# Rotation tables as columns of x, norm weights spread in DRAM, and first-pass weights in pieces

**Profiler page.** The page is one execution under the profiler, slowest core; times in us unless marked ns, Lnnn a source line. Parts: engine busy times, 40 slices in busy tenths (PEclk is TensorE's granted clock), DMA queues, the critical chain, the costliest instruction groups (busy, mean ns, idle before and its releaser), DMA issues. The chain is left out here.

```text
span 3809.5 us, 59028 instructions; the slowest of 8 cores (3786.1 to 3809.5 us)
## 1 busy us (share of the span) xinstructions
PE 3387.2 (89%) x19348; PEld 1636.4 (43%) x19348; DVE 1005.3 (26%) x2090; ACT 1593.7 (42%) x3386; POOL 297.8 (8%) x576
## 2 busy tenths in 40 slices
PE   1999996798999998978999999946799999999888
PEld 0544443344444444444444444423344444444333
DVE  0777884233221111113111110101431111110000
ACT  0755444766666665656666666620000000000000
POOL 0100000000000000010000000001000000000000
PEclk8999997598999999989999999977899999999998
DMA  9422213284666667784666666767534444444553
GB/s 172 139 71 89 74 47 79 92 158 96 114 115 114 106 111 137 133 199 105 111 108 112 106 107 120 140 153 182 150 54 77 77 77 76 78 70 82 110 118 78
DMA packets 118143, 412.73 MB, mean 108 GB/s; under 512 B 13664, under 2 KB 26592, under 8 KB 106848
## 3 DMA queue, kind: packets, MB, share of 16 engines
q0 software_dynamic: 67968, 271.78, 42.9%
q1 hardware_dynamic: 49888, 137.17, 11.3%
HBM read 613.54 MB, written 50.33 MB: 174 GB/s over the span
## 5 line engine op out<-in xcount | busy, mean ns | idle before, releaser
L982 ACT ACTIVATE tsb<-pb 128x512 f32<-128x512 f32 x1088 | 649.7, 597 | 624.6 <-PE pb L1064 610.6
L992 ACT ACTIVATE esb<-tsb 128x512 bf16<-128x512 f32 x1088 | 677.4, 623 | 16.1 <-DVE tsb L1013 16.1
L1080 PE MATMUL pb<-vt,esb 128*128 128x129 bf16 x4352 | 435.8, 228 | 77.6 <-ACT esb L992 46.7
L1080 PEld LDWEIGHTS pb<-vt,esb 128*128 128x128 bf16 x4352 | 298.9, 100 | 434.0 <-issue 361.1
L1064 PE MATMUL pb<-qb,kf 128*128 128x512 bf16 x1088 | 435.9, 404 | 16.0 <-DVE vsb L1043 8.1
L456 PE MATMUL pb<-wqb,lnT 128*128 128x512 bf16 x1024 | 231.5, 379 | 0.0
L1013 DVE TENSOR_TENSOR tsb<-tsb,cmsk 128x512 f32<-128x512 f32 x128 | 87.9, 689 | 402.7 <-ACT tsb L982 384.1
L456 PE MATMUL pb<-wkb,lnT 128*128 128x512 bf16 x512 | 120.3, 390 | 66.3 <-ACT lnT L325 66.3
L332 ACT ACTIVATE junk<-pb 128x128 bf16<-128x128 f32 x384 | 100.9, 278 | 162.2 <-PE pb L456 161.7
L1064 PEld LDWEIGHTS pb<-qb,kf 128*128 128x128 bf16 x1088 | 111.3, 102 | 132.5 <-issue 23.0
L648 ACT ACTIVATE tg0e<-pb 128x512 f32<-128x512 f32 x43 | 25.7, 597 | 304.2 <-PE pb L855 304.2
(11 more groups left out here) (319 smaller groups left out, 4625.1 us busy)
## 6 DMA issues: line engine op xcount, KB each, us to landing
xb<-xp SPq DMA_DIRECT2D x32, 1024.0 KB, 5.8
ring3m<-wgu POOLq DMA_DIRECT2D x36, 544.0 KB, 6.3
ring4m<-wgu POOLq DMA_DIRECT2D x34, 544.0 KB, 6.4
ring0m<-wgu POOLq DMA_DIRECT2D x34, 544.0 KB, 6.4
ring1m<-wgu POOLq DMA_DIRECT2D x34, 544.0 KB, 6.2
ring2m<-wgu POOLq DMA_DIRECT2D x34, 544.0 KB, 6.4
ring1m<-wd POOLq DMA_DIRECT2D x18, 512.0 KB, 6.4
ring2m<-wd POOLq DMA_DIRECT2D x18, 512.0 KB, 6.2
```

What stands on the lines that cost most here:

```text
L982: a.activation(tsb[n % 3][:], pb[SBK[n % 2]][:, 0:512], ACT.Tanh, scale=SCALE_IN).then_inc(tnh, 1)
L992: a.activation(esb[n % 6][:], tsb[n % 3][:], ACT.Exp, scale=50.0).then_inc(ex, 1)
L1080: y = t.matmul(pb[PVB[h // 2]][:, (h % 2) * 130:(h % 2) * 130 + 129], esb[n % 6][:, h * 128:(h + 1) * 128], vt[:, kc * 520 + g * 130:kc * ...
```

**Old kernel.**

- time, three runs: 4108.3, 3804.1, 3811.1 us; median 3811.1 us
- the profiled execution: 3811.06 us
- its span on the slowest core (core 7): 3809.5 us (cores: 3786.1 to 3809.5 us)
- mean granted TensorE clock of that core: 0.939 of full speed
- busy: TensorE / ScalarE / VectorE / GpSimd: 89% / 42% / 26% / 8% of the span
- DMA queues: GpSimd's (casting, weights) / the others' hardware queue: 271.78 MB / 137.17 MB
- first pass on the slowest core: about the first 600 us

**Task.**

```python
x = x + attn(layernorm(x))
x = x + ffn(layernorm(x))

def attn(x):                                  # head size D = 128
    q = (x @ Wq.T).reshape(b, t, H, D)
    k = (x @ Wk.T).reshape(b, t, G, D)
    v = (x @ Wv.T).reshape(b, t, G, D)
    cos, sin = _rotary_tables(t, D)           # 64 + 64 columns for each token
    q = _apply_rope(_rmsnorm(q, q_norm_w), cos, sin)
    k = _apply_rope(_rmsnorm(k, k_norm_w), cos, sin)
    att = softmax(50 * tanh(causal(q @ k.T / sqrt(D)) / 50))
    return (att @ v) @ Wo.T + bo

def _apply_rope(x, c, s):
    return concat([x1 * c + x2 * s, -x1 * s + x2 * c])
```

**Patch.**

- `xp` gets 128 more columns, which hold the cos and sin of each token. The separate array `cs`, its loads, its buffers `csb` and its semaphores go; each load of x brings 128 x 2176 float32 in place of 128 x 2048.
- The two norm weights, before two vectors of 128 that a load spread over the partitions, come from an array of 128 x 256 that the host has filled. Their loads stand between the x of tile 0 and that of tile 1, before they stood behind the x of tile 1.
- The two small constants are issued ahead of the x of tile 0.
- The weights of K and V come in four pieces of 2048 columns each, and tile 0's product waits for a piece at a time. Each of the four weights of Q also comes in four pieces, two of which are issued after each of the first eight rotation tables, where before all four were issued at the start.

```diff
--- before.py
+++ after.py
@@ -157,13 +157,11 @@
     def din(name, shape, dt=F32):
         return nc.dram_tensor(name, shape, dt, kind="ExternalInput").ap()
 
-    xp = din("xp", [T, C])
-    cs = din("cs", [T, 128])
+    xp = din("xp", [T, C + 128])
     wk = din("wk", [128, CC * 512])
     wv = din("wv", [128, CC * 512])
     wq = din("wq", [G, 128, CC * 512])
-    qnw = din("qnw", [128])
-    knw = din("knw", [128])
+    nws_in = din("nws_in", [128, 256])
     bo = din("bo", [C])
     ebias = din("ebias", [8])
     wo = din("wo", [4, 4, 128, 2048])
@@ -211,10 +209,9 @@
                 wkb = sb(sA, "wkb", [128, CC * 512], BF16)
                 wvb = sb(sA, "wvb", [128, CC * 512], BF16)
                 wqb = [sb(sA, f"wqb{g}", [128, CC * 512], BF16) for g in range(G)]
-                xb = [sb(sA, f"xb{i}", [128, C], F32) for i in range(2)]
+                xb = [sb(sA, f"xb{i}", [128, C + 128], F32) for i in range(2)]
                 lnb = sb(sA, "lnb", [128, C], BF16)
                 lnT = [sb(sA, f"lnT{i}", [128, C], BF16) for i in range(2)]
-                csb = [sb(sA, f"csb{i}", [128, 128], F32) for i in range(2)]
                 rtab = [sb(sA, f"rtab{i}", [128, 512], F32) for i in range(2)]
                 nwr = sb(sA, "nwr", [128, 512], F32)
                 rt1 = sb(sA, "rt1", [128, 512], F32)
@@ -244,9 +241,9 @@
                 OWNS = [sum(p % 2 == 0 for p in ORD[:i]) for i in range(NT + 1)]
 
                 res = sem("a_const"); nwl = sem("a_normw"); nws = sem("a_normw_neg")
-                lwk = sem("a_wk"); lwv = sem("a_wv"); lwq = [sem(f"a_wq{g}") for g in range(G)]
+                lwk = [sem(f"a_wk{i}") for i in range(4)]; lwv = [sem(f"a_wv{i}") for i in range(4)]
+                lwq = [sem(f"a_wq{g}") for g in range(G)]
                 ldx = [sem("a_x0"), sem("a_x1")]
-                ldc = [sem("a_cs0"), sem("a_cs1")]
                 tbk = sem("a_tab"); var = sem("a_var"); lsd = sem("a_lnsd"); nbz = sem("a_nbias")
                 aap = sem("a_apply"); tr = sem("a_tr"); lcp = sem("a_trcopy")
                 umm = sem("a_unit"); vmm = sem("a_v"); vcp = sem("a_vcopy"); vone = sem("a_vone")
@@ -256,19 +253,17 @@
                 with nc.Block() as blk:
                     @blk.sync
                     def _(s):
-                        s.dma_start(xb[0][:], xp[ORD[0] * 128:(ORD[0] + 1) * 128, :]).then_inc(ldx[0], 16)
                         s.dma_start(idb[:], idb_in).then_inc(res, 16)
                         s.dma_start(cvr[:], cvals[None, :].broadcast_to([128, 2])).then_inc(res, 16)
-                        s.dma_start(xb[1][:], xp[ORD[1] * 128:(ORD[1] + 1) * 128, :]).then_inc(ldx[1], 16)
-                        s.dma_start(nwr[:, 0:128], knw[None, :].broadcast_to([128, 128])).then_inc(nwl, 16)
-                        s.dma_start(nwr[:, 256:384], qnw[None, :].broadcast_to([128, 128])).then_inc(nwl, 16)
                         for i, p in enumerate(ORD):
                             if i >= 2:
                                 s.wait_ge(tbk, i - 1)
-                            s.dma_start(csb[i % 2][:], cs[p * 128:(p + 1) * 128, :]).then_inc(ldc[i % 2], 16)
-                            if i >= 2:
                                 s.wait_ge(aap, i - 1)
-                                s.dma_start(xb[i % 2][:], xp[p * 128:(p + 1) * 128, :]).then_inc(ldx[i % 2], 16)
+                            s.dma_start(xb[i % 2][:], xp[p * 128:(p + 1) * 128, :]).then_inc(ldx[i % 2], 16)
+                            if i == 0:
+                                for k in range(2):
+                                    s.dma_start(nwr[:, k * 256:k * 256 + 128],
+                                                nws_in[:, k * 128:(k + 1) * 128]).then_inc(nwl, 16)
                             if i >= 4 and ORD[i - 4] % 2 == 0:
                                 s.wait_ge(xtc, U0[i - 3])
                                 s.dma_start(qT[ORD[i - 4] // 2], qout[:]).then_inc(qst, 16)
@@ -280,17 +275,21 @@
 
                     @blk.gpsimd
                     def _(p):
-                        p.dma_start(wkb[:], wk).then_inc(lwk, 16)
-                        p.dma_start(wvb[:], wv).then_inc(lwv, 16)
-                        for g in range(G):
-                            p.dma_start(wqb[g][:], wq[g]).then_inc(lwq[g], 16)
+                        def piece(dst, src, k, done):
+                            p.dma_start(dst[:, k * 2048:(k + 1) * 2048],
+                                        src[:, k * 2048:(k + 1) * 2048]).then_inc(done, 16)
+
+                        for k in range(4):
+                            piece(wkb, wk, k, lwk[k])
+                        for k in range(4):
+                            piece(wvb, wv, k, lwv[k])
                         p.wait_ge(nwl, 32)
                         for o in (0, 256):
                             p.tensor_scalar_mul(nwr[:, o + 128:o + 192], nwr[:, o:o + 64], -1.0)
                             p.tensor_copy(nwr[:, o + 192:o + 256], nwr[:, o + 64:o + 128]).then_inc(nws, 1)
                         p.wait_ge(nws, 2)
                         for i in range(NT):
-                            p.wait_ge(ldc[i % 2], 16 * (i // 2 + 1))
+                            p.wait_ge(ldx[i % 2], 16 * (i // 2 + 1))
                             if i >= 2:
                                 p.wait_ge(rdn, U0[i - 1])
                             for k in range(2 if ORD[i] % 2 == 0 else 1):
@@ -299,9 +298,12 @@
                                     y = p.tensor_tensor(
                                         rtab[i % 2][:, o:o + 128].rearrange("p (a z) -> p a z", a=2),
                                         nwr[:, o:o + 128].rearrange("p (a z) -> p a z", a=2),
-                                        csb[i % 2][:, x * 64:(x + 1) * 64].unsqueeze(1)
+                                        xb[i % 2][:, C + x * 64:C + (x + 1) * 64].unsqueeze(1)
                                         .broadcast_to([128, 2, 64]), op=ALU.mult)
                             y.then_inc(tbk, 1)
+                            if i < 8:
+                                for k in (2 * i, 2 * i + 1):
+                                    piece(wqb[k // 4], wq[k // 4], k % 4, lwq[k // 4])
 
                     @blk.scalar
                     def _(a):
@@ -316,7 +318,7 @@
                             if i:
                                 a.wait_ge(tr, 2 * i)
                             o = (i % 2) * 8
-                            a.activation(lnb[:], xb[i % 2][:], ACT.Identity, bias=lst[:, o + 4:o + 5],
+                            a.activation(lnb[:], xb[i % 2][:, 0:C], ACT.Identity, bias=lst[:, o + 4:o + 5],
                                          scale=lst[:, o + 3:o + 4]).then_inc(aap, 1)
 
                         def ln_copies(i):
@@ -448,11 +450,13 @@
                                                     lnb[:, c * 128:(c + 1) * 128], idb[:])
                                 y.then_inc(tr, 1)
 
-                        def unit_mm(u, w):
+                        def unit_mm(u, w, parts=None):
                             if u >= 3:
                                 t.wait_ge(rdn, u - 2)
                             i = UNITS[u][0]
                             for c in range(CC):
+                                if parts and c % 4 == 0:
+                                    t.wait_ge(parts[c // 4], 16)
                                 y = t.matmul(pb[3 + u % 3][:, 0:512], lnT[i % 2][:, c * 128:(c + 1) * 128],
                                              w[:, c * 512:(c + 1) * 512], start=(c == 0), stop=(c == CC - 1))
                             y.then_inc(umm, 1)
@@ -471,25 +475,23 @@
                         for i in range(NT):
                             u = U0[i]
                             t.wait_ge(lcp, 2 * (i + 1))
-                            if i == 0:
-                                t.wait_ge(lwk, 16)
-                            unit_mm(u, wkb)
+                            unit_mm(u, wkb, lwk if i == 0 else None)
                             if i + 1 < NT:
                                 ln_tr(i + 1)
                             if u >= 2:
                                 unit_tr(u - 2)
-                            if i == 0:
-                                t.wait_ge(lwv, 16)
-                            else:
+                            if i:
                                 t.wait_ge(vcp, i)
                             for c in range(CC):
+                                if i == 0 and c % 4 == 0:
+                                    t.wait_ge(lwv[c // 4], 16)
                                 y = t.matmul(pb[2][:, 0:512], lnT[i % 2][:, c * 128:(c + 1) * 128],
                                              wvb[:, c * 512:(c + 1) * 512], start=(c == 0), stop=(c == CC - 1))
                             y.then_inc(vmm, 1)
                             for u in range(U0[i] + 1, U0[i + 1]):
                                 g = UNITS[u][1]
                                 if OWNS[i] == 0:
```

(14 more changed lines are left out.)

**Forecast.** The prediction took small loads to bound the first pass's opening, then bytes as the new limit. It summed 3811 - 50 + 3 = 3764 us, put the likeliest at 3762 us, and gave a range of 3738 to 3795.

**Effect.** Change in run time: -0.9%.

The kernel took 3776.21 us in the profiled execution, against 3811.06 us before. In some runs of either kernel the cores of a die ran longer at a lower granted clock (with these, the medians of ten runs each are 4051.23 us before and 3785.87 us after), and over the others the ratio is 0.991, with a 95% interval of 0.9878 to 0.9942: about 34 us of 3811 (22 to 46), less than 2%. The forecast was 3762 us, a gain of 49 us.

The account below looks back on a forecast made before the run.

Parts of the forecast that it names:

- chain of small loads: First pass opening: norm weights and tables queued behind weights and x hold tile 1's K product until 98.32 us.
- The start of dense work: First pass, tile 1's K product: dense work starts near 48 us instead of 98.3, saving 50 us.
- 7.6 MB by then: First pass opening: K and V weights, x of three tiles and norm weights; tile 0's V product ends near 38 to 46 us.
- The failed term: First pass until the eighth tile: x with two weight pieces, 2.2 MB per 13 us tile, costs perhaps 3 us.
- Slower by eight waits of 15 to 20 us: First eight tiles: slower loads make each wait, over 130 us against 50 saved, about 3890 us; chance of slower 0.04.
- a lower clock later: After the opening: a lower granted clock could take part of the gain back; no size given.

**Why the prediction was right in its direction and too large in its gain.**

The prediction said that the opening of the first pass was held by a chain of small loads, that dense work would start near 48 us instead of 98.3 us, that x and Q's weights together would then cost 3 us of waits, and that 50 - 3 us would come off.

**Main cause of the outcome.** Before, the weights of K, V and Q were six whole loads with rows of 16 KB, and each row of a small load took its turn beside one of them. Of the queue of the weights, core 7 has up to 120 us, before and after (packets, MB, share of the 16 engines):

```profile
q0 software_dynamic: 864, 12.58, 64.1%
```

```profile
q0 software_dynamic: 3456, 12.58, 65.8%
```

That is 14.6 KB for a packet on average before and 3.6 KB after. A load of 64 KB, eight rows for each of 16 DMA engines if they are spread evenly, cost 13.2 us, and four of them stood in a row ahead of the x of tile 2. It is the rows that cost, not the bytes: a constant of 1 KB, also 128 rows, landed at 21.28 us, 14.3 us behind the x of tile 0 (6.99 us). With rows of 4 KB in the other queue the load of 64 KB costs 3.2 to 4.0 us. With the weights in pieces alone, all four small loads kept, the first Q product of the first pass started at 166.8 us instead of 196.6 us; with the small loads merged or moved ahead and the weights whole it started at 193.5 us; with both at 158.1 us. So most of the gain, 29.8 of 38.5 us in the first pass, is there with the weights in pieces alone. That Q's pieces are also issued later than before is not what helps: with the whole change and all of them issued at the start, the first Q product started at 158.8 us. The whole kernel went from 3811.1 to 3776.2 us.

The DMA page of the Trainium skill (DMA: Bandwidth & Descriptors, section Queues, rings and completion order) says that each DMA engine goes round its queues and drains a whole packet of one before it switches. These runs agree: a small row cost 13.2 / 8 = 1.65 us beside whole weight loads, and 3.2 to 4.0 us / 8 = 0.4 to 0.5 us beside pieces. As an estimate from the rate of the core, one row of 16 KB on each of 16 engines takes 262 KB / 172 GB/s = 1.5 us (the rate between 60 and 80 us before), and one of 4 KB takes 66 KB / 219 GB/s = 0.3 us (the rate from 10 to 90 us after).

**The start of dense work was right.** The forecast was 48 us; tile 1's K product starts at 45.95 us on core 7. The forecast went by bytes, and that is what ended the opening: TensorE waited for the last piece of V's weights until 45.09 us. The sum itself fitted partly by luck. It had 7.6 MB by then; the core moved 9.3 MB in the first 46 us, with the x of a fourth tile and the first of Q's pieces among them, and did so at 219 GB/s from 10 us on where the forecast had 167 to 200.

**The reason given for it was only partly right.** The prediction saw the chain of small loads and held that the change helps because it takes them away. Taking them away with whole weight loads won 3.1 us to the first Q product (5.1 us as the mean of the cores, of 37.9), since x and the norm weights then waited for the same 16 KB rows: the x of tile 0 landed at 22.6 us instead of 7.0, the norm weights at 48.2 us. What the chain costs is set by the packets beside it.

**The failed term: 3 us for the tiles behind the opening.** The prediction took a tile at about 13 us, without a row for it, and found that 2.2 MB per tile are 169 GB/s, just carried. A tile of K and V takes TensorE 8.02 us at full clock; the trace of before already had K products that far apart:

```profile
116.18 3.62 PE L456 MATMUL pb<-wkb,lnT 128*128 128x512 bf16 x16
...
124.20 3.62 PE L456 MATMUL pb<-wkb,lnT 128*128 128x512 bf16 x16
```

For two pieces and one x in that time the core would need 2.16 MB / 8.02 us = 270 GB/s, and it moved 221, which gives 9.8 us for a tile. Tiles 1 to 8 took 10.0 us each, and the stretch from tile 1's K product to the first Q product grew from 98.3 to 112.2 us: 13.9 us instead of 3. That is the gap between the 47 us forecast for the first pass and the 38.5 measured, beside an opening that came 2 us earlier than forecast. Without Q's weights the stretch took 97.9 us, so the loss is theirs. In the whole time there are 14 us between the 3762 us forecast and the 3776.2 measured: 8.5 are this gap, 2 are in the forecast, whose own sum gives 3764, and 3.7 lie in the cores, since core 7 won 38.5 us in the first pass and the slowest core 34.8 us in all.

**Bytes are not the whole of that loss.** In the changed kernel they nearly are, 9.8 of the 10.0 us for a tile. But with Q's pieces spread over eleven tables instead of eight the DMA engines were busy only 0.84 and 0.72 of the time, and the first Q product still started at 158.0 us. With two buffers, a load of x starts only when the layernorm two tiles before is done, and TensorE's product of a tile waits, through ScalarE's order of work, for the x of the tile behind. That load took a median of 6.2 us from issue to landing where no weights of Q moved, 11.9 us beside them and 10.1 us with the pieces spread. The loads of x on core 7 between 47 and 110 us without Q's weights, in the changed kernel, and with the pieces spread and a third buffer of x, with KB each and median us to landing:

```profile
xb<-xp SPq DMA_DIRECT2D x8, 1088.0 KB, 6.2
```

```profile
xb<-xp SPq DMA_DIRECT2D x6, 1088.0 KB, 11.9
```

```profile
xb<-xp SPq DMA_DIRECT2D x7, 1088.0 KB, 11.3
```

A third buffer of x on top of the spreading (with the fourth group of Q's weights loaded over the first) brought the stretch back to 98.3 us with all weights moved, although a load of x still took 11.3 us. So there are two limits: the bytes, while two pieces move with each tile, and behind them x loads that weight pieces lengthen, in a loop of two buffers that has no room for it. Whether the third buffer alone, or another order of work on ScalarE, would do part of this stays open.

**Slower by eight waits of 15 to 20 us was the forecast's other side, at 0.04.** The waits were there but few and short: 10.3 us of TensorE's time in three waits.

**The granted clock.** The prediction feared a lower clock later. The mean of the cores was 0.938 to 0.944 before and 0.943 to 0.950 after, so no part of the gain was lost to it over the run. A small part was lost inside the first pass: behind a wait of 4.01 us the granted clock fell to 0.50, the lower level of 1.2 GHz, and the K product took 5.30 us instead of 3.62 us. Core 7 after:

```profile
60.00:66.00 6.00, 2.11 (x10) 0.78 (x8) 4.98 (x11) 2.25 (x4) 0.00 (x0) 1.00 1.03 242
66.00:68.00 2.00, 1.88 (x7) 0.82 (x8) 1.18 (x5) 0.74 (x2) 0.78 (x2) 0.77 1.05 226
68.00:70.00 2.00, 2.00 (x6) 0.74 (x5) 0.72 (x2) 1.70 (x1) 1.17 (x3) 0.50 1.04 187
```

Three such products add 4.9 us to the waits of 10.3 us; the kernel before had one of that kind too, of 5.58 us, 2.0 us too long, behind its long idle time. That makes 13.2 of the 13.9 us.

**What to carry to other kernels.**

Where a short load lands late, look at what moves in the other queue beside it: a 64 KB load cost 13.2 us beside rows of 16 KB and 3.2 to 4.0 us beside rows of 4 KB, so cutting the bulk load can be worth more than removing the small one. When a stall is removed, size the next stage by its own pace at full clock (8.02 us for a tile here, not an average over stalls), and ask whether its loads fit into that time. With two buffers, a prefetch of bulk data can cost time even when the DMA engines are not full (0.84 and 0.72 here), since it lengthens the load in flight; spreading it and one more buffer took that loss away together, and spreading alone did not. The last 8 us won so in the first pass could not be told from noise in the time of the whole kernel.

**What was not expected of the hardware.**

The rate as written rose with the smaller loads, and it is the count that rose. With the tables as columns of x in both, the core moved 193 GB/s between 10 and 90 us with the weights as whole loads of 2 MB (as written) and 219 GB/s with pieces of 512 KB. The columns are as in the stretches above:

```profile
10.00:90.00 80.00, 17.25 (x77) 8.03 (x78) 12.33 (x29) 13.84 (x21) 3.66 (x10) 0.96 1.01 193
```

```profile
10.00:90.00 80.00, 48.54 (x275) 24.10 (x276) 37.04 (x88) 37.04 (x77) 14.32 (x32) 0.96 1.03 219
```

What moved differs. In the same 80 us the queue of the weights (q0) and that of x (q1) had, whole and in pieces (packets, MB as written, share of the 16 engines):

```profile
q0 software_dynamic: 780, 11.47, 85.0%
q1 hardware_dynamic: 779, 3.99, 15.9%
```

```profile
q0 software_dynamic: 2556, 9.32, 72.3%
q1 hardware_dynamic: 1334, 8.15, 30.1%
```

The weights are float32 in DRAM and bfloat16 where they land, so they are read at twice the bytes that are written. Counted as read, it is 2 x 11.47 + 3.99 = 26.9 MB with whole loads and 2 x 9.32 + 8.15 = 26.8 MB with pieces, 337 and 335 GB/s: the same. So the size of the weight loads didn't change what the engines carried, only who waited for it. By this count a tile with one x and two pieces is 1.11 + 2.10 = 3.2 MB, an estimate of 9.6 us at 335 GB/s, beside the 10.0 measured; a forecast in bytes as written prices x and cast weights alike, though a written byte of the weights costs two read ones.

The DMA page of the Trainium skill (DMA: Bandwidth & Descriptors, section Bandwidth) advises to batch into loads of at least 1 MiB for 75% of the peak or more. A piece is 512 KB as written and 1 MiB as read, and no run here has smaller loads of weights, so the advice is neither borne out nor refuted by the equal rates.
